# Smaller units and later field batches in the building stage of a four-layer graph network

**Profile.** How to read it: one execution, slowest core, us unless ns; L and a number is a source line. 1 busy time by engine, 2 the same in 40 slices (tenths; PEclk the granted TensorE clock), 3 DMA queues, 4 the chain that set the end, 5 groups by cost and what they waited for, 6 DMA issues and landing times.

```text
span 991.8 us, 18685 instructions
## 1 busy us (share of the span) xinstructions
PE 836.5 (84%) x7375; PEld 603.3 (61%) x7375; DVE 681.4 (69%) x1219; ACT 434.6 (44%) x832; POOL 15.2 (2%) x19
## 2 busy tenths in 40 slices
PE   4478889999999999979987999979899999999050
PEld 0366667777777776444444444448799788788030
DVE  4999989888888885470036002272899799799992
ACT  5365667777777776230013001121644444443151
POOL 2300000000000000000000000000000000000000
PEclk9579999999999999989998999986999999999655
DMA  3210111111310000404330520000111211211002
GB/s 115 83 47 18 48 31 48 52 54 36 90 61 34 35 35 18 150 1 139 143 134 10 187 85 25 0 1 1 31 53 42 54 48 33 59 48 26 2 0 65
DMA packets 34769, 53.11 MB, mean 54 GB/s; under 512 B 6015, under 2 KB 23199, under 8 KB 34566
## 3 DMA queue, kind: packets, MB, share of 16 engines
q1 hardware_dynamic: 33734, 49.51, 15.5%
q0 software_dynamic: 832, 2.56, 0.9%
q10 hardware_dynamic: 128, 0.00, 0.0%
HBM read 40.20 MB, written 11.85 MB: 52 GB/s over the span
## 4 chain that ended last, share of the span: by engine, by line
issue 45%; PE 35%; DVE 15%; ACT 2%; DMA 1%; DVEq 0%; ACTq 0%; POOL 0%; POOLq 0%
PE acc L713 13%; PE acc L643 7%; PE acc L728 6%; PE acc L700 5%; PE acc L729 3%; DVE arena L1256 2%; DVE arena L1262 2%; DVE arena L1263 2%; DVE arena L1254 1%; DVE stats L1084 1%; PE acc L626 1%; DVE aggT L1273 1%; DVE x L1497 1%; DMA dst_i<-in_dst 1%; DVE mv L1071 1%
## 5 line engine op out<-in xcount | busy, mean ns | idle before, releaser
L838 PE MATMUL acc<-arena 128*125 (+2 forms) x1250 | 162.4, 280 | 12.6 <-DVE arena L1469 10.2
L728 PE MATMUL acc<-arena 128*128 128x100 f16 x1568 | 149.7, 213 | 24.6 <-DVE arena L1263 24.6
L838 PEld LDWEIGHTS acc<-arena 128*125 128x125 f32 (+1 forms) x1250 | 145.0, 187 | 26.3 <-issue 18.7
L728 PEld LDWEIGHTS acc<-arena 128*128 128x128 f16 x1568 | 131.4, 102 | 43.3 <-DVE arena L1263 29.6
L713 PE MATMUL acc<-arena 128*128 128x500 f32 (+3 forms) x350 | 153.0, 559 | 0.2 <-ACT arena L944 0.2
L729 PE MATMUL acc<-arena 128*128 128x50 f16 x1568 | 145.3, 192 | 0.0
L1016 ACT ACTIVATE arena<-aggT,col 128x1000 f32<-128x1000 f32 (+3 forms) x75 | 93.9, 1257 | 97.6 <-DVE arena L1469 97.6
L729 PEld LDWEIGHTS acc<-arena 128*128 128x128 f16 x1568 | 127.4, 99 | 15.3 <-issue 14.1
L643 PE MATMUL acc<-arena 125*128 125x512 fp8e4 (+1 forms) x700 | 132.3, 352 | 0.0
L1469 DVE SCALAR_TENSOR_TENSOR arena<-arena,col,acc 128x750 f32<-128x750 f32 (+3 forms) x100 | 102.4, 1024 | 23.7 <-ACT arena L1016 21.1
L1256 DVE TENSOR_TENSOR arena<-arena 128x4096 f16<-128x4096 f16 x49 | 112.0, 2285 | 0.0
(11 more groups left out here) (223 smaller groups left out, 914.0 us busy)
## 6 DMA issues: line engine op xcount, KB each, us to landing
arena<-counts SPq DMA_DIRECT2D x12, 1600.0 KB, 6.8
counts<-arena SPq DMA_DIRECT2D x25, 400.0 KB, 2.5
arena<-counts SPq DMA_DIRECT2D x50, 128.0 KB, 2.1
arena<-counts SPq DMA_DIRECT2D x25, 144.0 KB, 2.2
x<-in_x SPq DMA_DIRECT2D x5, 312.5 KB
normT<-inverse_degrees SPq DMA_DIRECT2D x1, 1562.5 KB, 6.4
out_x<-x SPq DMA_DIRECT2D x1, 1562.5 KB
arena<-counts SPq DMA_DIRECT2D x2, 400.0 KB, 3.0
```

The lines of the kernel that those rows point to most:

```text
L728: nc.tensor.matmul(to, lo[:, pr, :, c], key[:, pr, 0:2 * KW, c], start=True, stop=False)
L838: last = nc.tensor.matmul(acc[0:P, a, o * (D + 1):(o + 1) * (D + 1)], e3[ph % 2][0:m, c:c + P], hN[0:m, bass.ds(b, 1), 0:D + 1].rearrange( ...
```

**Timings so far.**

| | us |
|---|---|
| median of 3 runs | 996.22 (996.17 to 998.38) |
| the profiled execution | 993.64 |
| its span | 991.8 |
| TensorE busy | 836.5 (84%) |
| VectorE busy | 681.4 (69%) |
| ScalarE busy | 434.6 (44%) |
| one-hot matmuls of the building stage (L728) | first start 34.2, last start 398.6 |

**Computes.**

```python
edge_index = jnp.stack([src, dst])
x = _layernorm(x + _L0_gnn_ref(x, src, dst, edge_weight, w, bias))   # segment_sum(support[dst] * weight, src) + bias
x = _layernorm(x + _L1_gnn_ref(x, edge_index, ...))                  # mean of x[src] over dst, two linears, relu
x = _layernorm(x + _L2_gnn_ref(x, edge_index, ...))                  # mean of x[src] over dst, then an MLP
x = _layernorm(x + _L3_gnn_ref(x, edge_index, ...))                  # attention over the edges, layer norm, elu
```

**Change tried.** A unit has 16 chunks in place of 32; a slab still has 8, so there are two slabs in a unit and 98 units. The side steps of a pair of blocks keep their places among the slabs. The batches of fields, which stood in units 0, 2, 4, ... 12 of 49, now stand each 5 half-sized units ahead of the tile that needs them, the last in unit 83 of 98. The windows gathered into `normT` are held in a ring of 8. The degrees, the transposes of `x` and the flag are formed later; VectorE's part of the flag comes behind all products.

```diff
-    UC = 32
+    UC = 16
     UP = UC // 2
     UNITS = -(-NG // UC)
-    SLABS = 4
-    SC = UC // SLABS
+    SC = 8
+    SLABS = UC // SC
+    UB = DB // (GD * UC)
+    UT = TG // UC
...
-        EARLY = 5
-        win_all = [both_halves[:, 0:EARLY * WW], normT[:, 0:(NT - EARLY) * WW]]
+        EARLY, RING = 3, 8
...
-            k = int(t0 >= EARLY)
-            o = EARLY * k
-            return win_all[k][:, (t0 - o) * WW:(t1 - o) * WW].bitcast(I32).rearrange("p (e f) -> p e f", f=WORDS)
+            of, o = (both_halves, t0) if t0 < EARLY else (normT, (t0 - EARLY) % RING)
+            assert t1 <= EARLY or o + t1 - t0 <= RING
+            return of[:, o * WW:(o + t1 - t0) * WW].bitcast(I32).rearrange("p (e f) -> p e f", f=WORDS)
...
-            return range(4 * p, min(UNITS, 4 * p + 4))
+            return range(2 * UB * p, min(UNITS, 2 * UB * (p + 1)))
...
-        for t0, t1 in BATCHES[1:]:
-            for t in range(t0, t1):
-                AFTER[t0 - 1, 2].append(("window", t, 0))
+        BATCH_AT = {UT // 4: 1}
+        for n in range(2, len(BATCHES)):
+            BATCH_AT[UT * BATCHES[n][0] - UT // 2 - 1] = n
+        for u, n in BATCH_AT.items():
+            for t in range(*BATCHES[n]):
+                AFTER[u, SLABS - 1].append(("window", t, 0))
         for k in range(NQ):
-            AFTER[NT + 4 + k, 1].append(("xturn", k, 0))
-        AFTER[NT + 2, 0].append(("flag", 0, 0))
+            AFTER[5 * UT + UT // 2 * k, 0].append(("xturn", k, 0))
+        DEGREES_AT, FLAGS_AT = UNITS - UT // 2 - 1, UNITS - 1
+        AFTER[DEGREES_AT + 1, 0].append(("flag", 0, 0))
...
-                if b == NB // 2 + 2:
+                if b == NB - 2:
                     sp.wait_ge(deg_ready, 1)
...
                 pool.wait_ge(starts_ready, t + 1 if t < EARLY else NT)
+                wait(pool, win_ready, t - RING + 1 if t >= EARLY + RING else 0)
                 wait(pool, win_in[t % 4], 16 * (t // 4))
...
             for u in range(UNITS):
                 if u:
-                    adds(u - 1, (2, 3))
-                n = u // 2 + 1
-                if u % 2 == 0 and n < len(BATCHES):
-                    batch(n)
-                if u == NT:
+                    adds(u - 1, range(SLABS // 2, SLABS))
+                if u in BATCH_AT:
+                    batch(BATCH_AT[u])
+                if u == DEGREES_AT:
                     degrees()
-                if u == NT + 4:
-                    flags()
                 if u + 1 < UNITS:
                     plain_hots(u + 1)
-                adds(u, (0, 1))
+                adds(u, range(SLABS // 2))
                 if u + 1 < UNITS:
                     weighted_hots(u + 1)
-                if u % 2 == 0 and n < len(BATCHES):
-                    check(n)
-            adds(UNITS - 1, (2, 3))
+                if u in BATCH_AT:
+                    check(BATCH_AT[u])
+            adds(UNITS - 1, range(SLABS // 2, SLABS))
             for step in pair_steps(PAIRS):
                 if step[0] == "product":
                     add_product(*step[1:])
+            flags()
```

More of the change, by code:

```diff
@@ L65, in gnn_stack @@
     assert H * P == N and EC * P == E and EC % 2 == 0 and D == 128 and H % 2 == 1 and len(DGROUPS) == NQ
-    assert NT % 2 == 1 and UNITS == 2 * (NB - 1) + 1 and NT * TG >= UNITS * UC and 2 * NT * TG - MID < 2048
+    assert NT % 2 == 1 and UB * (NB - 1) < UNITS <= UB * NB and UT == 2 * UB and NT * TG >= UNITS * UC and 2 * NT * TG - MID < 2048
     with ExitStack() as ctx:
@@ L392, in gnn_stack @@
         BATCHES = [(0, 1)] + [(t, t + TB) for t in range(1, NT, TB)]
-        for t0, t1 in BATCHES[1:]:
-            for t in range(t0, t1):
-                AFTER[t0 - 1, 2].append(("window", t, 0))
+        BATCH_AT = {UT // 4: 1}
[4 more added lines that the diff above has]
+                AFTER[u, SLABS - 1].append(("window", t, 0))
         for k in range(NQ):
-            AFTER[NT + 4 + k, 1].append(("xturn", k, 0))
-        AFTER[NT + 2, 0].append(("flag", 0, 0))
+            AFTER[5 * UT + UT // 2 * k, 0].append(("xturn", k, 0))
+        DEGREES_AT, FLAGS_AT = UNITS - UT // 2 - 1, UNITS - 1
+        AFTER[DEGREES_AT + 1, 0].append(("flag", 0, 0))
+        assert max(BATCH_AT) < DEGREES_AT
         for p in range(PAIRS):
@@ L476, in _ @@
                 later(b)
-                sp.wait_ge(slab_out, min(2 * SLABS * (b + 1), UNITS * SLABS))
+                sp.wait_ge(slab_out, min(UB * SLABS * (b + 1), UNITS * SLABS))
                 sp.dma_start(c_dram[b], c_stage[b % 2].rearrange("p h l -> p (h l)")).then_inc(c_stored[b % 2], 16)
-                if b == NB // 2 + 2:
+                if b == NB - 2:
                     sp.wait_ge(deg_ready, 1)
@@ L697, in side @@
                     if k == 0:
-                        pe.wait_ge(slab_out, min(2 * SLABS * (a + 1), UNITS * SLABS))
+                        pe.wait_ge(slab_out, min(UB * SLABS * (a + 1), UNITS * SLABS))
                     for j, h in enumerate(BLOCKS[k]):
@@ L948, in _ @@
             for u in range(UNITS):
-                b = u // 2
-                if u % 2 == 0:
+                b = u // UB
+                if u % UB == 0:
                     wait(act, c_stored[b % 2], 16 * (b // 2))
-                if u % 4 == 0 and u >= 8:
-                    act.wait_ge(side_mm, SIDE["turn", 2 * (u // 4) - 3, NQ - 1] + 1)
+                if u % UT == 0 and u >= 2 * UT:
+                    act.wait_ge(side_mm, SIDE["turn", 2 * (u // UT) - 3, NQ - 1] + 1)
                 for s in range(SLABS):
@@ L956, in _ @@
                     act.wait_ge(slab_mm, n + 1)
-                    o = (u % 2) * (GD * UC) + s * (GD * SC)
+                    o = (u % UB) * (GD * UC) + s * (GD * SC)
                     bank = 2 * (n % 2)
@@ L965, in into @@
                         return t[:, :, o:o + GD * SC].rearrange("p h (j l) -> p h j l", l=GD)
-                    nc.scalar.activation(into(strip[u // 4 % 2][b % 2]), columns(P, KW), ACT.Copy, scale=1.0 / WS_)
+                    nc.scalar.activation(into(strip[u // UT % 2][b % 2]), columns(P, KW), ACT.Copy, scale=1.0 / WS_)
                     nc.scalar.activation(into(c_stage[b % 2].bitcast(F8)), columns(128, 0), ACT.Copy, scale=CS,
@@ L1244, in spread @@
             def spread(u, f, n):
-                t, o = u // 4, u % 4 * UC
+                t, o = u // UT, u % UT * UC
                 return keys[:, t, f, o:o + UC].rearrange("p (j c) -> p j c", c=2).unsqueeze(2).broadcast_to([128, UP, n, 2])
@@ L1250, in plain_hots @@
                 lo, key = hot[u % 2]
-                if u % 4 == 0:
-                    dve.wait_ge(side_out, SIDE["window", u // 4, 0] + 1)
+                if u % UT == 0:
+                    dve.wait_ge(side_out, SIDE["window", u // UT, 0] + 1)
                 wait(dve, slab_mm, SLABS * (u - 1))
```

**Effect.** Run time went up by 3.4%.

The kernel after takes 1,030.13 us (median of 4 runs, 1,030.05 to 1,031.99), the kernel before 996.57 us in the same comparison: a ratio of 1.0345, with a 95% interval of 1.0331 to 1.036. The change makes the kernel 33.6 us slower.

What follows compares the result with a forecast made beforehand. The prediction took TensorE to set the building stage's pace once the batches were over, with VectorE at most one unit ahead. It summed 996 - 1 (batches) + 20 (smaller units) - 2.5 (start) + 1 (flag) = about 1,014 us, range 984 to 1,028.

Steps and rivals of the forecast that it cites:

- The pace before was TensorE's once the batches were over: Building stage before, after the field batches: TensorE sets the pace, 22 units in 150 us, 6.8 us each.
- The 8.2 us a unit from 60 to 150 us: Earlier part of the building stage before, said to have a batch in every second unit: 11 units took 90 us.
- The smaller unit costs 1.8 us in each group of 128 chunks, three waits of 0.6 to 0.9 us, together +20 us: Hand-over of half units: TensorE waits for VectorE three times in eight, some 1.8 us in each of 11 groups, +20 us.
- A write costs 0.07 us besides its elements, 0.3 us more per 32 chunks: VectorE's one-hot writes: 0.52 ns an element and 0.07 us fixed; a unit's four go from 4.9 to 2.6 us.
- The batches cost about the same, -1 us in all: Spreading field batches on VectorE: about 4 us each before, 4.2 after; one moves from beside the first units, about -1 us.
- 17.5 - 13.6: Subtraction by which the prediction put the cost of one field batch before at about 4 us.
- idle time of distant units can't pay for a batch: Two one-hot buffers keep VectorE at most one unit ahead, so a batch still costs time: 4.2 us estimated after.
- Start and end: Building stage's first tiles are ready 2.5 us sooner; the flag, now formed at the end, adds about 1 us.
- The sum: Whole kernel: 996 - 1 + 20 - 2.5 + 1 = about 1,014 us.
- The way to faster, 977 us: Building stage: batches vanish in VectorE's 18.4 us of waits, small units stay in step, 977 us; chance of faster 0.22.

**Why the prediction was right in direction and too small.**

The main cause of the outcome is the smaller unit behind two buffers. VectorE can write only one unit ahead of TensorE. With units of 16 chunks that lead is half as long in time, and where TensorE's side steps leave a unit short, TensorE is through with it before the next tiles are written. With units of 32 chunks put back alone, everything else as after, the kernel took 996.05 us against 996.26 before; with four small buffers and VectorE two units ahead, it took 993.89 us. Writing as many and as small tiles, but handing them over in units of 32, cost 3 us. Below, a group is the work on 128 chunks, four large or eight small units.

**The pace before was TensorE's once the batches were over.** Right. A group without a batch took 27.1 us before, and 26.5 us in the run in which TensorE waited for no tile. The loss did not come from more work on TensorE: it has the same matmuls, in a group without a batch it is busy for 26.95 us in place of 26.61 at a granted clock of 1.00, and its waits for one-hot tiles between 85 and 385 us rose from 10.0 to 25.0 us, those for the fields of a batch from 3.4 (three batches) to 16.1 (five). The 8.2 us a unit from 60 to 150 us, which the prediction puts beside a batch in every second unit, mix units with and without one: the last batch stands in unit 10 of 49, and not in 12 as the text on the change has it, and its fields were transposed at 122 us.

**The smaller unit costs 1.8 us in each group of 128 chunks, three waits of 0.6 to 0.9 us, together +20 us.** The mechanism and the number of waits were right, the size was not, and this is the step that failed and carried most of the miss. A part of it is arithmetic: three waits of 0.6 to 0.9 us are 1.8 to 2.7 us, and the sum took the lower end without a reason; the upper end would have given 30 us. The trace shows exactly three waits in a group, of 0.62, 1.24 and 0.88 us, 2.7 us together, where before had one of 0.5, and a group of 29.7 us in place of 27.1. Over some 11 groups that is 2.6 x 11 = 29 us. The largest of the three falls on the lightest unit of the group, where the addition and the writes take 3.3 us and TensorE has only turns; it was estimated at 0.9 at most and took 1.24.

**A write costs 0.07 us besides its elements, 0.3 us more per 32 chunks.** The cost was right: writes of 800 elements follow each other after 0.49 us, of 2,048 after 1.13 us, 2.6 us for a unit's four. As a cause it is small, by the 3 us that the writes cost when they were halved but handed over in units of 32. The table for an SBUF source in the Trainium skill, "VectorE: DVE Perf Modes", section "The TRN2 errata — SBUF-src ops pay a fixed extra latency per instruction", gives 58 cycles plus the elements over the mode's factor. At its 0.96 GHz and two elements a cycle this gives an estimate of 0.48 us for 800 elements, and the trace agrees with it from start to start (0.49).

**The batches cost about the same, -1 us in all.** Wrong in sign, and the second step that failed. A batch was put at about 4 us before, by 17.5 - 13.6, where no row shows the 17.5, and at 4.2 after; in groups of 128 chunks it cost 4.7 and 5.4. The 5.4 us are 3.2 us in which TensorE waits for the fields and 2.2 us of longer busy time. In the kernels in which the granted clock stayed at 1.00 in such a group, TensorE was busy for only 0.9 to 1.0 us more with a batch; after, the clock was 0.95 in four of the five groups and fell to 0.50 soon after the wait. The prediction had no term for that. The place of the transposes alone does not make the price: with them two units later and nothing else changed, the wait for the fields was gone, but a batch cost 6.1 us and the kernel took 1,036.10. With large units and the same spread a batch cost 3.5 us. That idle time of distant units can't pay for a batch with two buffers agrees with both; with four buffers and the later transposes a batch cost 2.4 us.

The ledger: both kernels have six batches behind the first. Five of them come after the first short product (of 125 columns; each group has one) in the kernel after, and at 5.4 us, an estimate from the groups with a clock of 0.95, cost 27.0 us; two come there before and cost 9.5. Up to that product the kernel after is 12.1 us ahead, of which 2.3 are the earlier start, so that with 2.6 us for small units in between the three batches missing there were worth about 12.4. That leaves 27.0 - 9.5 - 12.4 = +5 us.

**Start and end.** The start was 2.3 us sooner (2.5 predicted). The flag formed at the end: from the start of the last two additions to the first matmul of the next part there are 1.58 us before and 2.94 after, +1.4 (1 predicted). The 14 matmuls behind it then took 8.2 us in place of 7.2, at a granted clock of 0.50 for their first 4 us, where before it was 0.71 and then 0.52. Not foreseen were some 3 us for the transposes of `x` and the degrees: the groups that hold them, with the flag's matmul, are together 6.2 us longer than their like after (31.4 us in place of 29.7, for one), and 3.3 us before (28.6 and 28.9 in place of 27.1). After, TensorE waits 2.6 us in four of these groups for ScalarE to evict the transposes, and in the group with the degrees 3.9 in place of 2.7 us for one-hot tiles; in the two groups of before it had only the wait of 0.5 us for one-hot tiles.

**The sum.** -2.3 for the start, +29 for the units, +5 for the batches, +3 for the transposes and degrees, +2.4 for the way from the last one-hot matmul to the first dense one (37.8 us before, 40.2 after, the flag in it), less 1.0 behind that, make +36, as the spans of the profiled executions do (1,028.3 - 991.8 = 36.5). The medians differ by 33.6, as the profiled execution of before was 2.9 us under its median. The prediction had +18 and its range ended 2 us under the measured 1,030.1.

**The way to faster, 977 us.** It was put as batches vanishing in VectorE's idle time while the small units stay in step. The condition was not met with two buffers. With four buffers, VectorE two units ahead and the transposes of the fields two units later the kernel took 978.18 us, but that is a different kernel, and the near match is luck: a batch still cost 2.4 us there and did not vanish, and groups without a batch came down to 26.5 us, for which the 977 had no term.

**What to carry to other kernels.**

A pair of buffers lets the producer be one unit ahead, whatever its average idle time: when units shrink, the number of buffers and the look-ahead have to grow, or units of unequal length starve the consumer. Before work is spread to fill idle time, ask how much lead the buffers can store at that place. Queuing a step that needs a producer's long job behind more other work pays only with such a lead: moving the transposes of the fields two units later brought 15.7 us with four buffers and cost 6 us with two. And a wait can cost more than its length, as the granted clock of the waiting engine may fall behind it.

**What the runs showed that was not expected.**

Splitting VectorE's writes in two costs less than their durations suggest. Each write of 800 elements lasts 0.57 us by the profile, but the next one starts after 0.49 us. So two halves cost VectorE 0.07 us more than one write of 1,600 elements, which is followed after 0.90 us, and not the 0.16 us that the durations (0.57 + 0.57 against 0.98 us) would give. Of those 16 x 0.07 = 1.1 us in a group of 128 chunks, 0.2 us reached the group's time when the writes of the kernel before were split.

Moving a step off a wait can cost time. With two buffers and the transposes of the fields two units later, the five waits of 3.2 us for the fields disappeared. In their place came 13.2 us more of waiting for one-hot tiles and 5.3 us for ScalarE, which evicts the transposes, and the kernel was 6 us slower.

TensorE's granted clock can fall after a wait. In the kernel after TensorE stood for 3.2 us at each of five batches; in four of the five groups the clock was 0.95, and in the one looked at closely it was 0.50, 1.2 GHz, from 169.8 to 171.8 us, soon after the wait ended at 168.3. In the fifth, from 218.07 to 253.76 us, the wait was the same and the clock 1.00, so the wait alone does not decide it. A batch kept TensorE busy for 2.2 us more in the one case and 0.8 to 1.0 in the other.
